# Clearing expert rows ahead, eight row buffers, and a last stage in tiles of 128 tokens

**Trace summary.** How to read it: one execution, slowest core, us unless ns; L and a number is a source line. 1 busy time by engine, 2 the same in 40 slices (tenths; PEclk the granted TensorE clock), 3 DMA queues, 4 the chain that set the end, 5 groups by cost and what they waited for, 6 DMA issues and landing times. The chain is left out here.

```text
span 1561.3 us, 37267 instructions
## 1 busy us (share of the span) xinstructions
PE 1292.6 (83%) x11474; PEld 1099.0 (70%) x11475; DVE 937.4 (60%) x3080; ACT 615.3 (39%) x1397; POOL 822.4 (53%) x860
## 2 busy tenths in 40 slices
PE   6999969999989369999999688689998997279930
PEld 5888847888878258878788577679887887156610
DVE  2777746777767463333334378657887995433336
ACT  1444525545434212222222189534444443134510
POOL 1522447777764264686660169666777763211156
PEclk8999989999998579999999889889999999589965
DMA  3100147666673360222200142376676661642223
GB/s 112 40 23 18 31 127 201 170 172 189 178 192 94 100 254 28 107 104 107 104 27 27 31 133 72 97 208 183 175 193 168 176 163 33 213 157 84 87 86 103
DMA packets 122630, 186.14 MB, mean 119 GB/s; under 512 B 36814, under 2 KB 107646, under 8 KB 119934
## 3 DMA queue, kind: packets, MB, share of 16 engines
q1 hardware_dynamic: 102154, 105.41, 23.8%
q10 hardware_dynamic: 10856, 42.71, 10.1%
q0 software_dynamic: 9488, 36.35, 6.8%
HBM read 129.72 MB, written 57.80 MB: 120 GB/s over the span
## 5 line engine op out<-in xcount | busy, mean ns | idle before, releaser
L1261 ACT ACTIVATE xa_m_pT<-xa_m_ps_t 121x400 f32<-121x400 f32 (+1 forms) x384 | 180.6, 504 | 194.5 <-PE xa_m_ps_t L1142 190.4
L1142 PE MATMUL xa_m_ps_t<-xa_qs,xa_ks 112*121 112x200 f32 (+1 forms) x768 | 155.9, 309 | 11.1 <-POOL xa_qs L1070 9.0
L1123 PE MATMUL xa_m_ps_s<-xa_ks,xa_qs 96*100 96x362 f32 x512 | 136.2, 348 | 33.5 <-PEq L155 20.9
L1070 POOL TENSOR_TENSOR xa_qs<-xa_m_nzT,xa_w_pick 16x800 fp32r<-16x800 f32 x64 | 99.1, 1549 | 103.6 <-ACT xa_m_nzT L1249 73.3
L1303 DVE TENSOR_REDUCE xa_m_nmx<-xa_m_ps_s 100x2 f32<-100x722 f32 x128 | 115.0, 905 | 49.7 <-PE xa_m_ps_s L1123 48.5
L1142 PEld LDWEIGHTS xa_m_ps_t<-xa_qs,xa_ks 112*121 112x121 f32 (+1 forms) x768 | 128.0, 188 | 23.0 <-issue 7.5
L1311 DVE CUSTOM_DVE_ANT_0 xa_m_junk<-xa_m_ps_s,xa_mb 100x361 bf16<-100x361 f32 x256 | 125.5, 529 | 8.2 <-issue 8.0
L1885 DVE TENSOR_TENSOR ff_h<-ff_ps_u,ff_rg 128x512 f32<-128x512 f32 x64 | 44.3, 692 | 118.0 <-PE ff_ps_u L1803 74.6
L1108 POOL DMA_INDIRECT xs<-xa_m_xo,r_slot x64 | 65.9, 1030 | 72.5 <-DVE r_slot L1406 62.7
L1833 PE MATMUL ff_ps_y<-w_split,ff_hT_hi 128*128 x256 | 98.2, 416 | 7.0 <-DVE ff_hT_lo L1889 5.2
L1123 PEld LDWEIGHTS xa_m_ps_s<-xa_ks,xa_qs 96*100 96x100 f32 x512 | 73.0, 170 | 35.8 <-issue 34.5
(11 more groups left out here) (334 smaller groups left out, 3814.2 us busy)
## 6 DMA issues: line engine op xcount, KB each, us to landing
xa_ks<-kd ACTq DMA_DIRECT2D x180, 181.0 KB, 3.7
kd<-xa_kp SPq DMA_DIRECT2D x64, 362.0 KB, 3.8
w_raw<-in_ff_w POOLq DMA_DIRECT2D x4, 3072.0 KB, 10.4
xa_ctx<-in_ctxT SPq DMA_DIRECT2D x32, 361.0 KB, 4.5
xa_qs<-qd SPq DMA_DIRECT2D x192, 50.0 KB, 2.3
ff_x<-xs SPq DMA_DIRECT2D x72, 128.0 KB, 2.0
w_first<-in_ff_w POOLq DMA_DIRECT2D x3, 3072.0 KB, 10.4
ys<-ff_y SPq DMA_DIRECT2D x72, 128.0 KB, 1.7
```

Source lines behind the costliest of these rows:

```text
L1070: pool.tensor_tensor(qs[k][rows, h, :, :, :].rearrange("p r g n -> p (r g) n"), nzT[h][rows, :].unsqueeze(1).to_broadcast([ONES, 8, ROWS]) ...
L1123: done = pe.matmul(ps_s[0:ROWS, 2 * (p % 2) + r, 0:KEYS_EVEN], qs[at.slot(1)][0:PACK, p // 4, r, p % 4, :], ks[k][0:PACK, p, :], start=Tru ...
L1142: done = pe.matmul(ps_t[0:kn, u % 2, g * 2 * ROWS:(g + 1) * 2 * ROWS], ks[k][0:PACK + ONES, 2 * t + g, k0:k0 + kn], qs[at.slot(0)][0:PACK ...
L1261: act.activation(pT[at.slot(0, 2)][0:kn, 4 * t:4 * t + 4, c, :], ps_t[0:kn, u % 2, 0:QUAD].rearrange("p (h n) -> p h n", h=4), ACT.Exp).th ...
```

**Old kernel.**

| what | value |
|---|---|
| median of 3 runs | 1561.17 us (1560.6 to 1562.6) |
| profiled execution, its own time | 1562.95 us |
| its span | 1561.3 us |
| PE busy | 1292.6 us (83%) |
| DVE, POOL, ACT busy | 937.4, 822.4, 615.3 us |

**Reference program.**

```python
logits = x_flat @ Wr + br
topk_w, topk_idx = jax.lax.top_k(softmax(logits), 2)
topk_w = topk_w / clip(topk_w.sum(-1, keepdims=True), 1e-09)
h = einsum('nc,ech->neh', x_flat, W1) + b1
h = gelu(layernorm(h, g1, be1))
expert_out = einsum('neh,eho->neo', h, W2) + b2
y = sum(take_along_axis(expert_out, topk_idx) * topk_w, axis=1)
x = layernorm(x + y)
```

**Patch.** The tails are no longer filled at the end of the attention stages. Instead all of `xs` is cleared: one half by 32 DMAs in self-attention, the other half by 32 DMAs in the ReLU stage. The tables of tiles are worked out with one tile on each partition and turned into a row by two small matmuls. In the ReLU stage the second half of the down projection comes after the transposes. The GELU stage has eight row buffers in place of four. Slots and weights of the tokens are written to DRAM element by element and read back as [128 tokens, 13 tiles], and the combining stage takes 13 tiles of 128 tokens in place of 16 of 100. A store of split biases moves from the end of self-attention to its step 12.

```diff
+def zero_pieces(xs):
+    rows = SPARE // PIECES
+    pieces = xs[0:SPARE].rearrange("(n b c r) d -> n b c (r d)", n=PIECES, c=2, r=8)
+    zeros = xs[SPARE:SPARE + 16].rearrange("(c r) d -> c (r d)", r=8).unsqueeze(0).to_broadcast([rows // 16, 2, 8 * D])
+    return pieces, zeros
...
+                if isinstance(i, int) and i == 12:
+                    sp.wait_ge(fb_lo_done, 1)
+                    for k, t in enumerate((fb_hi, fb_lo)):
+                        for n in range(2):
+                            sp.dma_start(bd[n, k], t[n * E1:(n + 1) * E1, :].bitcast(F32)).then_inc(fb_out, 16)
...
+                if isinstance(i, int) and i in CLEAR:
+                    sp.wait_ge(cleared, 16)
+                    for n in CLEAR[i]:
+                        sp.dma_start(xs_piece[n], xs_zeros).then_inc(cleared_rows, 16)
+                if not isinstance(i, int):
+                    for n in (2, 3):
+                        sp.dma_start(xs_piece[i * 2 + n], xs_zeros).then_inc(cleared_rows, 16)
...
-            tables.fill_tails(sp, xs, 0)
...
-            tables.wait_filled(sp)
...
-            tables.fill_tails(pool, xs, 2)
...
             tables.count(pe, ps_o[0:ROWS, 0:E])
+            tables.turn(pe, ps_o)
...
-    def fill_tails(self, eng, xs, n):
-
-        E = self.routes.experts
-        eng.wait_ge(self.tails_done, 1)
-        for e in self.part(n):
-            row = eng.value_load(self.routes.tail[0:1, e:e + 1], min_val=0, max_val=E * CAP - P)
-            eng.dma_start(xs[bass.ds(row, P), :].rearrange("(a r) d -> a (r d)", a=16), xs[SPARE:SPARE + P, :].rearrange("(a r) d -> a (r d)", a=16)).then_inc(self.filled[n], 16)
...
+    def turn(self, pe, ps):
+        T = self.routes.tiles
+        pe.wait_ge(self.step, self.STEPS)
+        for n in range(2):
+            done = pe.matmul(ps[0:1, n * T:(n + 1) * T], self.col[:, n:n + 1], self.ident[0:T, 0:T], start=True, stop=True)
+        done.then_inc(self.turned, 1)
...
-        dve.tensor_tensor(self.past, by_tile(self.endf[:, :]), by_expert(one[:, 0:T]), ALU.is_le)
+        dve.tensor_scalar(past, endf, tile, None, ALU.is_le)
...
+    def store_by_token(self, eng, slots, weights):
+
+        r = self.routes
+        eng.wait_ge(self.step, self.STEPS)
+        eng.wait_ge(self.weighed, 2)
+        for k in (0, 1):
+            eng.dma_start(slots[k].rearrange("(b r) -> r b", r=ROWS), r.slot[:, k, :], allow_slow_non_contiguous=True).then_inc(self.token_out, 16)
+            eng.dma_start(weights[k].rearrange("(b r) -> r b", r=ROWS), r.weight[:, k, :], allow_slow_non_contiguous=True).then_inc(self.token_out, 16)
+
+    def load_by_token(self, eng, slots, weights):
+        r, full = self.routes, TOKENS // P
+        eng.wait_ge(self.token_out, 64)
+        for k in (0, 1):
+            for to, by in ((r.token_slot, slots), (r.token_weight, weights)):
+                eng.dma_start(to[:, k, 0:full], by[k][0:full * P].rearrange("(t p) -> p t", p=P), allow_slow_non_contiguous=True).then_inc(self.token_in, 16)
+                eng.dma_start(to[0:TOKENS - full * P, k, full:], by[k][full * P:].unsqueeze(1), allow_slow_non_contiguous=True).then_inc(self.token_in, 16)
...
+                if at.on(0):
+                    sp.dma_start(xs_piece[i + PIECES // 2], xs_zeros).then_inc(s["cleared"], 16)
...
-                    for k in both:
-                        need(pe, hT_sb[k], i)
...
-                    done.then_inc(s["y_ps"], 1)
+                    down_half(0, i - 1, at_post)
                 if main:
                     h_transposes(0, i)
...
+                if post:
+                    down_half(1, i - 1, at_post).then_inc(s["y_ps"], 1)
                 if main:
                     gate_and_up(1, i, par, at)
...
-    x = [st.sb(f"x{k}", [P, D]) for k in ring]
+    AHEAD = 8
+    x = [st.sb(f"x{k}", [P, D]) for k in range(AHEAD)]
...
+            RELEASE = {-4: (0,), -3: (1,), -1: range(2, len(GROUPS))}
...
+                if isinstance(i, int) and i == 5:
+                    tables.store_by_token(sp, *by_token)
+                if isinstance(i, int) and i == T - 1:
+                    tables.load_by_token(sp, *by_token)
+            tiles(sp, body, AHEAD, AHEAD)
+            sp.wait_ge(tables.token_in, 128)
...
-                    pool.indirect_dma_start(pick[n][b % 4][:, :], None, ys, bass.IndirectOffsetOnAxis(ap=routes.slot[:, n, b:b + 1], axis=0)).then_inc(pick_landed[n][b % 4], 16)
+                    pool.indirect_dma_start(pick[k][b % 4][0:n, :], None, ys, bass.IndirectOffsetOnAxis(ap=routes.token_slot[0:n, k, b:b + 1], axis=0)).then_inc(pick_landed[k][b % 4], 16)
...
-            for b in range(SEQS):
-                if b + 3 < SEQS:
+            for b in range(TOKEN_TILES):
+                if b + 3 < TOKEN_TILES:
                     fetch(b + 3)
-                nm.pool_rstd(pool, b + 1, minus_half[0:ROWS, :])
+                nm.pool_rstd(pool, b + 1, minus_half[:, :])
```

More of the change, by code:

```diff
@@ L55 @@
 CAP = SEQS * ROWS + P
+TOKENS = SEQS * ROWS
+TOKEN_TILES = (TOKENS + P - 1) // P
 SPARE = E1 * CAP
@@ L248, in self_attention @@
     stored = [st.sem(f"stored{k}") for k in (0, 1)]
-    cleared, fb_in, fb_hi_done, fb_lo_done, fb_out = (st.sem(n) for n in ("cleared", "fb_in", "fb_hi", "fb_lo", "fb_out"))
+    cleared, cleared_rows, fb_in, fb_hi_done, fb_lo_done, fb_out = (st.sem(n) for n in ("cleared", "cleared_rows", "fb_in", "fb_hi", "fb_lo", "fb_out"))
     xs_spare = xs[SPARE:].rearrange("(r k) d -> r k d", r=ZERO_ROWS)
+    xs_piece, xs_zeros = zero_pieces(xs)
+    CLEAR = {1: range(0, 4), 2: range(4, 7), 3: range(7, 10), 12: range(26, 29), 13: range(29, 32)}
     with st.block() as block:
@@ L307, in _ @@
                 sp.wait_ge(stored[par], landed(SEQS // 2 - 1))
[L308 to L311, removed]
             sp.wait_ge(fb_out, 64)
-            sp.wait_ge(cleared, 16)
+            sp.wait_ge(cleared_rows, 16 * PIECES // 2)
         @block.gpsimd
@@ L833, in project_queries @@
             if isinstance(i, int) and i == 2:
-                pe.wait_ge(s["r_in"], 64)
+                pe.wait_ge(s["r_in"], 80)
             for c in range(KC):
@@ L977, in cross_attention @@
         beat = st.sb("beat", [ROWS, 2])
-    tables = TileTables(st, routes, iota, ones, pT[0][0:1, :, :, :].rearrange("p h c n -> p (h c n)"))
+    column = st.sb("column", [P, 1])
+    tables = TileTables(st, routes, column, ones, ident, pT[0][:, :, :, :].rearrange("p h c n -> p (h c n)"))
     ps_s = st.ps("ps_s", [P, 4, BANK])
@@ L1005, in _ @@
         def _(sp):
-            for t, n in ((wr, f"{routes.name}_wr"), (br, f"{routes.name}_br"), (rank_in, "before"), (iota, "iota")):
+            for t, n in ((wr, f"{routes.name}_wr"), (br, f"{routes.name}_br"), (rank_in, "before"), (iota, "iota"), (column, "column")):
                 sp.dma_start(t.ap(), dram[n]).then_inc(s["r_in"], 16)
@@ L1288, in _ @@
             pipeline(act, SEQS, 4, 3, 4, body, ring=4, begin=-1)
-            tables.fill_tails(act, xs, 1)
         @block.vector
@@ L1394, in route @@
                     dve.tensor_tensor(routes.so_far[1 - k][:, :], routes.so_far[k][:, :], hots[k][:, :], ALU.add).then_inc(s["so_far"], 1)
-                if p == 3 and isinstance(i, int) and i == SEQS + 2:
-                    tables.tails(dve, ps_o[0:ROWS, 0:E])
                 if p == 6:
@@ L1436, in _ @@
             pipeline(dve, SEQS, 3, 3, 4, body, ring=4, begin=-1)
-            tables.tile_rows(dve)
+            tables.tile_rows(dve, ps_o)
     st.sems += lead.sems
@@ L1456, in __init__ @@
         self.row = sb("row", [P, tiles], I32)
-        self.end, self.tail = (sb(n, [P, experts], I32) for n in ("end", "tail"))
+        self.end = sb("end", [P, experts], I32)
         self.room = sb("room", [P, experts], F32)
         self.ntf = sb("ntf", [ROWS, experts], F32)
+        self.token_slot = sb("token_slot", [P, 2, TOKEN_TILES], I32)
+        self.token_weight = sb("token_weight", [P, 2, TOKEN_TILES], F32)
 class TileTables:
-    SHARE = 3, 2, 3
-    def __init__(self, st, routes, iota, ones, room):
-        self.routes, self.iota, self.ones = routes, iota, ones
+    def __init__(self, st, routes, column, ones, ident, room):
+        self.routes, self.column, self.ones, self.ident = routes, column, ones, ident
         E, T = routes.experts, routes.tiles
@@ L1473, in sb @@
             return st.sb(f"tb_{n}", shape, dt)
-        self.one = sb("one", [1, E])
+        self.one = sb("one", [T, E])
         self.nt, self.nt2 = sb("nt", [ROWS, E], I32), sb("nt2", [ROWS, E], I32)
[L1476 to L1480, removed]
+        self.endf, self.begin, self.base, self.past, self.inside, self.within, self.at, self.row = (room[0:T, n * E:(n + 1) * E] for n in range(8))
+        self.col = room[0:T, 8 * E:8 * E + 8]
+        self.one_set, self.counted, self.step, self.turned, self.done = (st.sem(f"tb_{n}") for n in ("one", "counted", "step", "turned", "done"))
     def prepare(self, pool):
@@ L1500, in wait_filled @@
```

(139 more changed lines are left out.)

26 lines of the change are left out of this document (9 added, 17 removed).

**Predicted.** TensorE was taken to bound most stages, a wait for rows and the gathers the places changed. Terms -5 - 2 - 5.5 - 8 - 5 + 9 + 3 = -13.5 us gave 1547.5 us; predicted 1547 us, range 1534 to 1563.

**Outcome.** New time over old: 0.987, so faster.

The changed kernel takes 1541.66 us (median of four runs, 1538.98 to 1543.55) where the kernel before took 1561.88 us beside it: a ratio of 0.987 (95% interval 0.985 to 0.989), 20.2 us faster. The profiled execution after took 1542.3 us, its span is 1540.2 us.

A forecast was written before the change was run, and what follows sets the result against it.

The forecast's parts named there:

- the ends of the attention stages: Ends of both cross-attentions: without fills and with shorter tables, about 5 us saved in the second, 2 us in the first.
- the last stage: Combining stage, paced by GpSimd: thirteen steps instead of 16 save between nothing and 9.6 us; 8 us taken.
- reading the elements back: Before the combining stage: 6,400 pieces of 4 bytes read back, up to 23 us, 9 us exposed as an estimate.
- the stores of the elements: GELU stage, step 5: writing slots and weights may hold back results, costing 3 us.
- The bias store at the end of self-attention: Self-attention: moving this store gives back the 1 us that clearing costs.
- the clearing's cost: Clearing some 28 MB beside TensorE work: 1 us added, given back by the moved bias store.
- The order of the ReLU stage: ReLU experts: reordered down projection saves at most the 7.0 us idle before it; 5 us taken.
- The eight buffers: Start of GELU stage: two more tiles of about 3.1 us fit in TensorE's 8.96 us wait for rows; 5.5 us saved.
- the far case: 4-byte pieces cost 58 ns both ways: 20 us exposed, 12 us stalled stores, half the savings: 1580 us; slower overall 0.14.

**Why the prediction was right.**

The forecast was 1547 us, 14 us faster; the kernel became 20.2 us faster (1561.88 to 1541.66 us), within the range of 1534 to 1563 us. The terms were right in kind, but most had the wrong size, and it is partly luck that the total came so near: the ends of the attention stages gave 8.6 us more than forecast, the last stage 3.8 us more, reading the elements back cost 5.1 us less, and against these the stores of the elements cost some 13 us more.

**The main cause is the ends of the three attention stages.** With only the clearing of rows, the new tables and the moved bias store, and everything else as before, the kernel took 1546.0 us beside 1562.2 us: 16.1 us of gain. Its trace shows where: behind the last scatters no fills by DMA are left, and the three ends are 4.1, 4.0 and 7.6 us shorter, 15.7 us together. The prediction named the fills and put the two cross-attentions at 5 and 2 us; in the changed kernel they gave 7.6 and 3.9 us. In the second one it counted only how long GpSimd kept issuing fills behind the last scatter, 5.4 us. But a fill took 4.2 us from its issue to its landing and the last scatters of the changed kernel 2.6 us, and the next stage waits for the landing. With the old tables put back, still without fills, the ends grew by 2.6 and 0.1 us only, so the fills, not the length of the tables, are most of it. The bias store at the end of self-attention was taken as a wash with the clearing's cost. Moving it gave 4.1 us by the trace (it was not run alone), and the clearing, 28 MB beside the work, cost nothing that shows: the ReLU stage is 350.5 us long before, and 350.4 and 352.6 us in the two kernels that clear in it with the old order.

**The order of the ReLU stage** (the second half of the down projection behind the transposes) was put at 5 us and at most the 7.0 us that TensorE stood idle before the down projection. With the old order put back the kernel was 9.0 us slower by the medians and 5.8 us by the ratios to the kernel before; the stage is 6 to 11 us longer with it. Whether 7.0 us was passed is not settled, but it was no bound. Between two changes of expert a tile's period fell from 9.88 to 9.45 us, 14 us over 32 tiles: the idle time of the page counts the gaps that it sees, and TensorE's busy time in the stage fell as well, from 318.6 to 313.6 us. Part of that is given back: the next experts' weights are needed sooner, and the two tiles at which TensorE waits for them take 14.7 us in place of 12.1 us.

**The eight buffers** of the GELU stage were put at 5.5 us, as two tiles of 3.1 us (which make 6.2 us), since SyncE can't load rows while it waits for weights. That wait of 9.0 us is gone, and in the kernel with the last stage of before and no element transfers the GELU stage is 143.9 us long in place of 149.8 us, 5.9 us shorter. With four buffers put back into the whole change the kernel took 10.2 us more (1551.9 us), because there TensorE waits for rows 28.0 us, 7.1 of them at the weights and 20.9 at the element stores.

**The stores of single elements** (6,400 pieces of 4 bytes, issued at one step of the GELU stage) were the step that failed most. They were put at 3 us, without a working, and at 12 us in the far case; they stop TensorE for 13.9 us, and the tile behind the stop, at the low clock, takes 4.9 us in place of 3.1 us. The queue was not followed to its consumer. Once the first store of 1,600 pieces is through, a piece takes 56 ns, and the four stores hold the 16 engines for some 19 us, while four result buffers at 3.1 us a tile cover 12. The forecast had 58 ns at hand, this queue's mean packet of 1.0 KB, as an upper bound; that it is so near the 56 ns is chance, as a piece of 4 bytes has no fixed price: with the stores issued one by one at steps 5, 30, 33 and 36 a piece took 9 ns, the wait was gone and the kernel took 1525.2 us. That is 16.5 us less than with all four at step 5. Why the pieces become slow when four such stores follow each other stays open.

**The last stage** was put at 8 us of gain; it is 11.8 us shorter. A step takes 3.04 us where it took 3.19 us; its two gathers of 128 rows take 1.00 and 0.95 us, and those of 100 rows took 1.06 and 1.00 us. Reading the elements back was put at 9 us by half of 58 ns each. A piece took 9 ns, and the reading cost 3.9 us (6.9 us from the last result to the next stage, in place of 3.0 us before and with the element transfers left out), through another path: SyncE issues the eight loads in 5.4 us, and the last two result stores go out only behind them. Taken together the element stores, the loads and the 13 tiles lose: with the combining stage of before put back and without the element transfers the kernel took 1532.6 us, 9.1 us less. With the stores spaced and the 13 tiles kept it took 1525.2 us, 7.4 us less than that.

So the GELU stage and the combining stage, which two of the title's three parts change, cost 3.7 us together, and the stages before them gave 24.8 us; the difference of the spans is 21.1 us.

**What to carry to other kernels.**

Follow a slow transfer through its queue to whoever needs what stands behind it, and set its time against the slack of the ring in tiles: the same 6,400 pieces cost 16 us in one go and left TensorE no such wait when issued one by one, three of the four stores late in the stage. Don't take the price of a small piece from another kind of packet, or from one place for another: here it was 9 or 56 ns. At the end of a stage count to the landing of the last transfer, not to its issue, and move what doesn't depend on the stage's last data (clearing, bias stores) to its middle. An idle time of the page is no upper bound for what a new order brings; compare the period of a tile.

**What the runs showed of the hardware.**

A stored piece of 4 bytes took the DMA engines 9 ns in a store of 1,600 that was issued alone and in the first of four in a row, and 56 ns from the second of these on (rows of the DMA view: 1,606 packets at 63.5% of 16 engines in 1.4 us, and 4,378 at 102.3% in 15 us). The slowness reaches what follows: from 1383 to 1390 us, with result stores and loads of rows, 834 packets at 105.5% make 142 ns for a packet, where this queue's mean packet in the kernel before took 58 ns. It is not the tensor that is written: the weights' store, slow as the second of four, took 9 ns a piece when it was issued alone. A load of 4 bytes was fast with all eight in a row. The windows of the changed kernel at the loads (span, length, busy us of PE, PEld, DVE, ACT and POOL, granted clock, DMA share, GB/s):

```profile
1479.90:1482.00 2.10, 2.10 (x9) 1.07 (x7) 0.00 (x0) 0.80 (x3) 0.00 (x0) 1.00 0.44 64
1482.00:1484.00 2.00, 0.01 (x1) 0.00 (x0) 0.00 (x0) 0.38 (x1) 0.00 (x0) 1.00 0.65 5
1484.00:1486.00 2.00, 0.00 (x0) 0.00 (x0) 0.00 (x0) 0.00 (x0) 0.00 (x0) 0.76 0.65 5
1486.00:1488.00 2.00, 0.00 (x0) 0.00 (x0) 0.00 (x0) 0.00 (x0) 0.00 (x0) 0.50 0.63 133
```

The shares times the lengths make 4.8 us of 16 engines, with the last result stores in it: at most 12 ns for each of the 6,400 pieces. From 1482 to 1486 us, when nothing else is moved, 4,735 packets at 65.2% make 9 ns. The Trainium skill ("DMA: Bandwidth & Descriptors", Specifications) says that below 512 bytes the DMA engines do a read-modify-write. At 9 ns a piece the store issued alone shows no more cost than the loads; no run here shows the read itself.

The start of the GELU stage ran at the low clock level for longer in the changed kernel. The first row is its window, the second that of the kernel with the combining stage of before, whose code up to there is the same:

```profile
1330.30:1347.60 17.30, 16.05 (x40) 9.58 (x40) 5.96 (x31) 4.71 (x10) 2.22 (x4) 0.50 1.03 404
```

```profile
1326.00:1343.00 17.00, 15.14 (x59) 9.55 (x59) 8.24 (x42) 7.03 (x16) 2.76 (x5) 0.86 1.03 400
```

At a granted clock of 0.50 (1.2 GHz) the first result came 23.6 us after the stage's start, 4.1 us later than before. In the same stretch the clock was 0.50 with the stores spaced and with the old tables, 0.86 with the old ReLU order and 0.83 in the kernel before. So it is not the change that decides it; what lets the clock rise earlier in one profile than in the other stays open.
